# Two expert mixtures in one kernel: sorting each tile by expert on TensorE, scattering it as sub-blocks of four slots, and plain fp32 expert blocks

## The chip, the core and the metric
The kernel runs on one NeuronCore of one Trainium2 chip. Its five engines have queues of their own and meet at semaphores: TensorE (PE, its weight loads are shown as PEld), VectorE (DVE), ScalarE (ACT), GpSimd (POOL) and SyncE (SP). SP, ACT and POOL can issue DMA transfers; POOL alone issues indirect ones, whose row addresses come from a list. The metric is device time in microseconds (us), the median of several executions.

## The reference
The input has 32 images of 64 channels, 16x16. In order: a position term is added; a linear-attention block with a 5x5 depthwise convolution; then, on 8192 tokens of 64 channels, four residual blocks, each on the layer norm of the tokens: causal attention over the batch, a mixture of experts, a linear attention, and a second mixture of experts. The two mixtures are the part that the change touches. For one of them:

```
logits   = x @ gate_w + gate_b                 # 16 experts
top 2 of softmax(logits), their two shares scaled to a sum of 1
h        = silu(x @ w1[e]) * (x @ w2[e])       # 64 -> 128
y        = sum over the two experts e of share[e] * (h @ w3[e])   # 128 -> 64
t        = t + y
```

All of it is fp32 and dense in the reference. The kernel computes only the two chosen experts of each token.

## The kernel before
**Tiles and parts.** The tokens lie in SBUF as `X`, 64 tiles of 128 tokens by 64 channels. A mixture works in two parts of 32 tiles. Each part is *routed* (layer norm, gate, the two experts of each token, and a slot for each of its two copies), *scattered* (the tokens are written to slots in HBM, `XD`), run through the *experts* (units of two blocks of 256 slots, each block of one expert; 24 units a part, outputs to `YD` in HBM), *gathered* (the two outputs of each token back into SBUF, `GY`) and *combined* (each times its share, added to `X`).

**Routing** (`route_tensor`, `route_scalar`, `route_vector`). DVE and ACT normalise two groups of 16 tiles. ACT rounds a tile to fp32r (L1085) and DVE subtracts that from it (L1175), so a tile is 128 columns: a high half and a low half. PE turns each tile (L1006), ACT copies it out (L1091), and one fp32r product a tile gives the logits (L1012). DVE then runs a chain of dependent instructions over 32 tiles x 16 experts = 512 elements (L1190 to L1206), each waiting for the one before by a semaphore of its own. PE counts ranks with two products (L1021, L1022). DVE makes slots of them (L1215 to L1233), and the owner of each block (L1237 to L1241). Part 1 is routed right behind part 0; only then do PE, ACT and DVE go on to the experts.

**Scatter and gather** (`scatter`, L980; `gather`, L992). POOL issues one indirect DMA for each tile and each of its two choices, 64 a part each way, a row for each of 128 tokens. A scattered row has 128 floats, the high and the low half; a gathered one 64.

**Experts** (`sync`, `tensor`, `scalar`, `vector`). The loops are rolled in groups of four units. SP reads the experts of a unit from SBUF into registers (L964) and copies their weights `WR`, which stay in SBUF, into a buffer `wb` by DMA (L967). ACT issues the loads of slots (L1107) and the stores of outputs (L1128), rounds the weights (L1102) and the hidden values (L1124) to fp32r, copies the turned slots out of PSUM (L1113) and computes silu (L1118). DVE takes the low parts (L1249, L1262), the product of the two halves of the hidden layer (L1256) and adds the two halves of the output (L1272). PE makes four transposes (L1033), eight products with 256 columns (L1049) and eight with 128 columns (L1060) a unit. ACT may load the first slots of a part when all its scatters have landed.

**Where it stands in the program** (`build`). Mixture 1 is routed, scattered and run in `stage_mixture`, with the gather and the combination of its part 0; the gather of its part 1 runs on POOL in `stage_linear`, and DVE combines it there. `stage_linear` also routes and scatters part 0 of mixture 2, between its own two halves. A second `stage_mixture` routes part 1 and runs the experts of both parts and the gather of part 0. `stage_out` gathers part 1, combines both parts, turns the tokens back and stores the output. Between stages all engines meet at a barrier.

Of the kernel before, what the change touches and what calls it, by code (L numbers as in the profile page):

```python
# [16 lines left out]
F32 = mybir.dt.float32  # L17
# [7 lines left out]
P = 128  # L25
# [28 lines left out]
def stage_norm(nc, sem, A, K, Xc, xn, wqkv, brow, rows2, wproj, rowk, epsv):  # L54


    with ExitStack() as st:
# [29 lines left out]
        with nc.Block() as block:  # L87
            @block.sync
            def _(sp):
# [9 lines left out]
                for name in ("iota", "fill", "reset"):  # L99
                    sp.dma_start(K[name][:], A["k_" + name]).then_inc(later, 16)  # L100
                sp.dma_start(upper[:], A["k_upper"]).then_inc(later, 16)
                sp.wait_ge(later, 64)

            @block.gpsimd
            def _(pool):
# [5 lines left out]
                pool.wait_ge(later, 64)  # L111
# [299 lines left out]
def stage_attend(nc, sem, A, K, Xc, QKf, V, FM, wproj, X, WR, XD, zeros, zeroed, weights_in):  # L411

    with ExitStack() as st:
# [18 lines left out]
        with nc.Block() as block:  # L432
            @block.sync
            def _(sp):
# [7 lines left out]
                for part in range(PARTS):  # L442
                    rows = XD[part].rearrange("(p a b) c -> p a (b c)", p=P, b=4)
                    sp.dma_start(rows, zeros[:].unsqueeze(1).to_broadcast(rows.shape)).then_inc(zeroed, 16)
# [389 lines left out]
BS = 256  # L834
# [3 lines left out]
NU = -(-(2 * TH * P // BS + E - 1) // UNIT)  # L838
NBLK = NU * UNIT
WC = 2 * HID + C  # L840


class Mixture:

# [5 lines left out]
    def __init__(self, nc, sem, kept, A, K, X, L, WR, XD, YD, GY_last):  # L852
# [18 lines left out]
        self.scattered = sems(*(f"sc{h}" for h in range(PARTS)))
# [4 lines left out]
    def routing_room(self, st, tag, parts, ps, xm=None, sq=None, **lent):  # L876


        def sb(name, shape, dt=F32):
            if name in lent:  # L880
                return lent[name]
            return st.enter_context(self.nc.sbuf_tensor(self.L + tag + name, shape, dt))
        self.ps = ps
        self.ln.xm = sb("xm", [P, Q // PARTS, 2, 2 * C])[:] if xm is None else xm
        self.ln.sq = sb("sq", [P, 2, QG * 4 * C])[:] if sq is None else sq
        for part in parts:
            self.HL[part] = sb(f"hl{part}", [P, TH, 2, C])
        self.XS = sb("xs", [P, 4, 4 * P], F32R)
        self.lg, self.key, self.one1 = sb("lg", [P, TH, E]), sb("key", [P, TH, E]), sb("one1", [P, TH, E])
        self.tot, self.cum, self.off = sb("tot", [P, E, TH], F32R), sb("cum", [P, E, TH]), sb("off", [P, E, TH])  # L890
        self.nbk = sb("nbk", [P, E, TH * P // BS])
        self.blk = sb("blk", [P, 4, E])
        self.own = sb("own", [P, NBLK, E])
        self.ownf = sb("ownf", [P, NBLK])
        self.slotf = sb("slotf", [P, TH])

    def blocks_room(self, st, sem, outlives):
# [4 lines left out]
        def sems(*names):  # L902
# [3 lines left out]
        self.xb = sb("xb", [P, 4, 4, P])  # L906
        self.xt = sb("xt", [P, 2, UNIT * BS], F32R)
        self.wb = sb("wb", [P, 4, UNIT, WC])
        self.wr = sb("wr", [P, 4, 2, UNIT, WC], F32R)
        self.gate = sb("gate", [P, 2, UNIT * BS])  # L910
        self.hid = sb("hid", [P, 2, UNIT * BS])
        self.hh = sb("hh", [P, 2, UNIT * BS], F32R)
        self.hlo = sb("hlo", [P, 2, UNIT * BS], F32R)
        self.yb = sb("yb", [P, 4, 4 * C])
        self.own_v, = sems("ov")
        self.x_in, self.w_in, self.stored = (sems(*(f"{n}{j}" for j in range(4))) for n in ("xl", "wl", "ys"))
        self.turned, self.xt_out, self.up1, self.up2, self.down = sems("bt", "bx", "b1", "b2", "bd")
        self.w_hi, self.w_lo, self.silu, self.prod, self.h_hi, self.h_lo, self.y_out = sems(
            "wh", "wo", "si", "pr", "hh_", "ho", "yo")


    def free(self, eng, sem, part, n, depth):

        if isinstance(n, int) and n < depth:
            if part:
                eng.wait_ge(sem, part * NU)
        else:
            eng.wait_ge(sem, part * NU + n - depth + 1)

    def steps(self, eng, body):  # L930

        for n in range(8):
            body(n, n % 4, n // 4)
        last = (NU - 3) // 4
        with eng.Fori(2, last) as i:
            for j in range(4):
                body(i * 4 + j, j, i)
        for n in range(4 * last, NU):
            body(n, n % 4, n // 4)

    def filled(self, part, j, i):

        return 16 * (part * ((NU + 3 - j % 4) // 4) + i + j // 4 + 1)


    def unit_rows(self, t, n):

        rows = t.rearrange("(n b p s) c -> n p b (s c)", b=UNIT, p=P, s=BS // P)
        return rows[bass.ds(n, 1)].rearrange("n p b c -> p (n b) c")
# [7 lines left out]

    def sync(self, sp):
        for part in range(PARTS):
            def fetch(n, j, i):  # L960

                self.free(sp, self.w_lo, part, n, 4)
# [845 lines left out]
```

## Time and profile before
| | us |
|---|---|
| median of three runs | 1098.71 |
| lowest and highest run | 1096.27, 1105.03 |
| profiled execution, span from first to last instruction | 1099.1 |
| DVE busy (share of the span) | 698.3 (64%) |
| PE busy | 602.3 (55%) |
| POOL busy | 589.1 (54%) |
| ACT busy | 410.9 (37%) |

The profiled execution's own time is its span; no other figure was taken of it. Busy times of overlapping instructions are counted once. A share over the whole span is a mean over stages that have different limits, so the sections below read it by stage. TensorE's clock has two levels, 1.2 and 2.4 GHz; a granted clock of 0.50 in the profile is the lower one and 1.00 the higher. A matmul in plain fp32 stands in the trace as two records, each with a weight load of its own; one in fp32r, and a transpose, as one.

### The profile page before, as it was taken

Reading aid. Unit: us, or ns where it says so; the run is one execution under the profiler, and the core shown is the slowest. Engines: PE = TensorE matmul, PEld = TensorE weight load, DVE = VectorE, ACT = ScalarE, POOL = GpSimd, SP = SyncE. Lnnn points to the kernel's source line nnn. Section 1 sums busy time; section 2 is a strip of 40 time slices with the busy share of each in tenths; the row PEclk is TensorE's granted clock in tenths of the full one; section 3 lists DMA queues with packets and bytes.
Section 4 is the critical chain, followed back from the end, with each engine's and each line's share of the span. In section 5 each row is a group of like instructions: output and inputs, shape, how many; then the busy total and the mean of one; then the engine's idle time right before and its main releaser. Section 6 shows DMA issues by size and latency. Waiting matters only on the chain. (4 is left out here: it accounts for less than half of the span.)

```text
span 1099.1 us, 12315 instructions
## 1 busy us (share of the span) xinstructions
PE 602.3 (55%) x3397; PEld 478.4 (44%) x3397; DVE 698.3 (64%) x1125; ACT 410.9 (37%) x688; POOL 589.1 (54%) x558
## 2 busy tenths in 40 slices
PE   2789776213310588477279841598155884783000
PEld 2774773213310587477144431244044774772000
DVE  6482474686670598478877589775458893885111
ACT  1454225131300576467224232143135773771000
POOL 0242141420777778777477600677205777775775
PEclk9979887555555799699679865698557996996555
DMA  3000991000211698688261100011104985882211
GB/s 106 7 1 1 207 354 25 0 1 0 94 46 52 198 292 243 198 249 241 57 103 24 24 1 0 38 46 53 53 22 147 299 259 185 261 250 62 55 35 38
DMA packets 126199, 118.91 MB, mean 108 GB/s; under 512 B 24917, under 2 KB 111525, under 8 KB 126147
## 3 DMA queue, kind: packets, MB, share of 16 engines
q1 hardware_dynamic: 56104, 54.93, 16.5%
q10 hardware_dynamic: 53659, 38.16, 11.9%
q0 software_dynamic: 16384, 25.20, 8.4%
q8 instruction: 23, 0.38, 0.1%
q14 instruction: 29, 0.24, 0.1%
HBM read 42.73 MB, written 44.04 MB: 79 GB/s over the span
## 5 line engine op out<-in xcount | busy, mean ns | idle before, releaser
L980 POOL DMA_INDIRECT blocks_x<-L_ffnmhl,L_ffnslot x192 | 198.5, 1034 | 162.9 <-DVE L_ffnslot L1233 105.0
L992 POOL DMA_INDIRECT gy_last<-blocks_y,L_ffnslot x128 | 129.7, 1013 | 57.0 <-issue 38.4
L992 POOL DMA_INDIRECT L_ffngy<-blocks_y,L_ffnslot x128 | 128.1, 1001 | 39.0 <-issue 39.0
L1033 PE MATMUL L_ffnps<-ident,L_ffnxb 128*128 128x128 f32 x384 | 65.5, 300 | 128.3 <-DMA L_ffnxb<-blocks_x 118.6
L1249 DVE TENSOR_TENSOR L_ffnwr<-L_ffnwb,L_ffnwr 128x640 fp32r<-128x640 f32 x96 | 79.2, 826 | 69.7 <-ACT L_ffnwr L1102 68.9
L1049 PE MATMUL L_ffnps<-L_ffnxt,L_ffnwr 128*128 128x256 f32 x768 | 118.3, 299 | 3.0 <-ACT L_ffngate L1118 2.4
L980 POOL DMA_INDIRECT blocks_x<-L_ffnlhl,L_ffnslot x64 | 66.3, 1036 | 82.3 <-DVE L_ffnslot L1233 63.1
L1102 ACT CAST L_ffnwr<-L_ffnwb 128x640 fp32r<-128x640 f32 x96 | 69.8, 727 | 108.5 <-issue 86.5
L1033 PEld LDWEIGHTS L_ffnps<-ident,L_ffnxb 128*128 128x128 f32 x384 | 44.7, 151 | 138.7 <-issue 107.8
L1049 PEld LDWEIGHTS L_ffnps<-L_ffnxt,L_ffnwr 128*128 128x128 f32 x768 | 101.4, 197 | 4.5 <-issue 3.2
L1060 PE MATMUL L_ffnps<-L_ffnwr,L_ffnhlo 128*128 128x128 f32 x384 | 92.8, 280 | 0.0
L1060 PE MATMUL L_ffnps<-L_ffnwr,L_ffnhh 128*128 128x128 f32 x384 | 88.6, 268 | 6.6 <-DVE L_ffnhlo L1262 6.2
L1256 DVE TENSOR_TENSOR L_ffnhid<-L_ffngate,L_ffnps 128x512 f32<-128x512 f32 x96 | 65.5, 686 | 34.4 <-ACT L_ffngate L1118 31.6
L1060 PEld LDWEIGHTS L_ffnps<-L_ffnwr,L_ffnhh 128*128 128x128 f32 x384 | 74.7, 195 | 8.7 <-issue 6.9
L1537 ACT CAST l_vh<-l_vg 128x512 fp32r<-128x512 f32 x64 | 39.6, 619 | 98.2 <-DVE l_vg L1597 98.2
L1060 PEld LDWEIGHTS L_ffnps<-L_ffnwr,L_ffnhlo 128*128 128x128 f32 x384 | 75.0, 195 | 0.0
L1113 ACT CAST L_ffnxt<-L_ffnps 128x512 fp32r<-128x512 f32 x96 | 56.2, 585 | 48.3 <-PE L_ffnps L1033 40.8
L1472 PE MATMUL l_ps<-l_xT,l_wv 128*128 128x512 f32 x128 | 71.7, 652 | 1.2
L1006 PE MATMUL L_ffnps<-ident,L_ffnmhl 128*128 128x128 f32 x96 | 22.5, 428 | 90.0 <-DVE L_ffnmhl L1175 66.6
L1272 DVE TENSOR_REDUCE L_ffnyb<-L_ffnps 128x256 f32<-128x512 f32 x96 | 65.8, 685 | 3.7 <-PE L_ffnps L1060 3.5
L1597 DVE SCALAR_TENSOR_TENSOR l_vg<-l_ps,lw_bv,l_gain 128x512 f32<-128x512 f32 x64 | 48.0, 751 | 29.7 <-PE l_ps L1472 29.7
L1262 DVE TENSOR_TENSOR L_ffnhlo<-L_ffnhid,L_ffnhh 128x512 fp32r<-128x512 f32 x96 | 66.2, 689 | 0.4
(289 smaller groups left out, 1387.4 us busy)
## 6 DMA issues: line engine op xcount, KB each, us to landing
L_ffnwb<-WR SPq DMA_DIRECT2D x192, 160.0 KB, 3.4
L_ffnxb<-blocks_x ACTq DMA_DIRECT2D x96, 256.0 KB
blocks_x<-zeros SPq DMA_DIRECT2D x2, 6144.0 KB, 29.9
blocks_y<-L_ffnyb ACTq DMA_DIRECT2D x96, 128.0 KB
WR<-in_L_ffn_w SPq DMA_DIRECT2D x10, 512.0 KB, 11.0
blocks_x<-L_ffnmhl,L_ffnslot POOLq DMA_INDIRECT x192, 2.2
Xc<-in_x SPq DMA_DIRECT2D x4, 512.0 KB, 7.5
L_ffngy<-blocks_y,L_ffnslot POOLq DMA_INDIRECT x128
```

The source lines that it names most:

```text
L980: pool.indirect_dma_start(self.XD[part], bass.IndirectOffsetOnAxis(self.slot[:, part, k, t:t + 1], 0), self.HL[part][:, t].rearrange("p a ...
L992: pool.indirect_dma_start(self.GY[part][:, k, t], None, self.YD[part], bass.IndirectOffsetOnAxis(self.slot[:, part, k, t:t + 1], 0)).then_ ...
L1033: ins = pe.transpose(ps[:, j % 2, s * P:(s + 1) * P], self.xb[:, j % 4, s], K["ident"][:])
L1049: ins = pe.matmul(ps[:, bank + j % 2, slots], self.wr[:, j % 4, k, b, c0:c0 + HID], x[:, slots], start=(k == 0), stop=(k == 1))
L1060: ins = pe.matmul(o, h[:, j % 2, s * P:(s + 1) * P], self.wr[:, j % 4, :, s * P // BS, 2 * HID:WC], start=(k == 0), stop=(k == 1))
L1102: act.copy(self.wr[:, j % 4, 0], self.wb[:, j % 4]).then_inc(self.w_hi, 1)
L1113: act.copy(self.xt[:, j % 2], ps[:, j % 2, :]).then_inc(self.xt_out, 1)
L1249: dve.tensor_tensor(self.wr[:, j % 4, 1], self.wb[:, j % 4], self.wr[:, j % 4, 0].bitcast(F32), ALU.subtract).then_inc(self.w_lo, 1)
L1256: dve.tensor_tensor(self.hid[:, j % 2], self.gate[:, j % 2], ps[:, 4 + j % 2, :], ALU.mult).then_inc(self.prod, 1)
L1262: dve.tensor_tensor(self.hlo[:, j % 2], self.hid[:, j % 2], self.hh[:, j % 2].bitcast(F32), ALU.subtract).then_inc(self.h_lo, 1)
L1272: dve.tensor_reduce(self.yb[:, j % 4].rearrange("p (s c) -> p s c", c=C), y, AX.X, ALU.add).then_inc(self.y_out, 1)
L1472: pe.matmul(ps[:, n % 2, :], wv[:, h].rearrange("p a c -> p (a c)"), xT[:, BC * (k % KP):BC * (k % KP + 1)].rearrange("p b n -> p (b n)"), ...
```

## The change
- **Scatter by sub-blocks.** A sub-block is four slots of one expert, 4 x 64 floats, a row of 1 KB in `XD`. In each tile the 256 copies are sorted by expert, each expert's share padded to whole sub-blocks: at most 76 sub-blocks (304 slots) a tile.
- **The sort is done on chip.** For each tile ACT computes the distance of each of 304 slots from the middle of the token's two slots, DVE compares it with half their distance (a 0/1 matrix, `hot`), and PE multiplies four times: 76 columns of `hot` with the tile's 64 channels. ACT copies the rows of two tiles from PSUM to `xs`, a ring of 8 tiles. POOL issues one indirect DMA a tile, 76 rows, into `XD`; 32 a part.
- **Routing** keeps tokens in plain fp32: pairs of tiles are turned together, and the 32 gate products use 64 rows each. DVE's chain gets more steps: sub-blocks instead of slots, a place for each sub-block row (`place`), and gather addresses by bit operations, which follow the order in which units store.
- **Experts.** A unit is still two blocks of 256 slots, now 64 sub-blocks each, and there are 27 units a part. PE makes two transposes, eight plain fp32 products of 64 rows and 128 columns, and four plain fp32 products of 64 columns, whose `w3` is read from `WR` directly. The weights `w1` and `w2` are copied inside SBUF, one block by ACT and one by DVE. PE, ACT and DVE each read the experts into registers. SP issues the loads and the stores. The loops are unrolled over both parts of a mixture.
- A few constants are added, the zeroed part of `XD` is smaller, and `stage_linear` lends its rooms differently.

The core of the diff:

```diff
+SB = 4
+SBT = (2 * P + E * (SB - 1)) // SB
+TS = SBT * SB
 PARTS = 2
 TH = NT // PARTS
 UNIT = 2
-NU = -(-(2 * TH * P // BS + E - 1) // UNIT)
+BSB = P // UNIT
+BS = BSB * SB
+NU = -(-((TH * SBT + E * (BSB - 1)) // BSB) // UNIT)
 NBLK = NU * UNIT
+NSB = NBLK * BSB
+NX = 8
...
+    def landed(self, eng, part):
+        for j in range(NX):
+            eng.wait_ge(self.scattered[j], 16 * (part + 1) * (TH // NX))
...
     def scatter(self, pool, part):
-        for k in range(2):
-            pool.wait_ge(self.slotted, 2 * part + k + 1)
-            for t in range(TH):
-                pool.indirect_dma_start(self.XD[part], bass.IndirectOffsetOnAxis(self.slot[:, part, k, t:t + 1], 0),
-                                        self.HL[part][:, t].rearrange("p a c -> p (a c)"), None
-                                        ).then_inc(self.scattered[part], 16)
+        pool.wait_ge(self.placed, part + 1)
+        for i in range(TH):
+            t = part * TH + i
+            pool.wait_ge(self.xs_out, t // 2 + 1)
+            pool.indirect_dma_start(self.XD[part], bass.IndirectOffsetOnAxis(self.place[0:SBT, part, i:i + 1], 0),
+                                    self.xs[:, t % NX], None).then_inc(self.scattered[t % NX], 16)
...
     def route_tensor(self, pe, part, between=lambda: None):
+        for i in range(TH):
+            pe.wait_ge(self.tr_ev, 4 * part + i // 8 + 1)
+            half = slice(i % 2 * C, (i % 2 + 1) * C)
+            ins = pe.matmul(ps[:, 2 + i % 2, i // 2 * E:(i // 2 + 1) * E],
+                            self.XT[half, i // 8, i // 2 % 4 * P:(i // 2 % 4 + 1) * P], self.gw[half], start=True, stop=True)
...
+        for t in range(part * TH, (part + 1) * TH):
+            pe.wait_ge(self.hot_out, t + 1)
+            if t % 2 == 0 and t >= 4:
+                pe.wait_ge(self.xs_out, t // 2 - 1)
+            for s in range(SB):
+                c0 = t % 2 * SB * C + s * C
+                ins = pe.matmul(ps[0:SBT, 4 + t // 2 % 2, c0:c0 + C], self.hot[:, t % 4, s * SBT:(s + 1) * SBT],
+                                self.XN[part][:, t % TH], start=True, stop=True)
+            ins.then_inc(self.sorted, 1)
+        pe.wait_ge(self.xs_out, (part + 1) * TH // 2)
...
+    def stage(self, eng, engine, copy, n, b0, b1, done):
+        found = self.experts(eng, engine, n, b0, b1)
+        if n >= 3:
+            eng.wait_ge(self.up, n - 2)
+        for b in range(b0, b1):
+            ins = copy(self.wr[:, n % 3, b], self.WR[:, bass.ds(found[b - b0], 1), 0:2 * HID].rearrange("p a w -> p (a w)"))
+        ins.then_inc(done, 1)
...
+        def up(n):
+            pe.wait_ge(self.xc_out, n + 1)
+            pe.wait_ge(self.w_act, n + 1)
+            pe.wait_ge(self.w_dve, n + 1)
+            if n >= 2:
+                pe.wait_ge(self.prod, n - 1)
+            for b in range(UNIT):
+                for w in range(2):
+                    for half in range(2):
+                        rows = slice(half * C, (half + 1) * C)
+                        ins = pe.matmul(ps[:, 2 + n % 2 * 2 + half, w * BS + b * P:w * BS + (b + 1) * P],
+                                        self.wr[rows, n % 3, b, w * HID:(w + 1) * HID],
+                                        self.xc[rows, n % 2, :, b * BSB:(b + 1) * BSB], start=True, stop=True)
+            ins.then_inc(self.up, 1)
+        def down(n, found):
...
+            for b in range(UNIT):
+                for half in range(2):
+                    c0 = (2 * b + half) * C
+                    ins = pe.matmul(ps[:, 6 + n % 2, c0:c0 + C], self.hid[:, n % 2, b, half],
+                                    self.WR[:, bass.ds(found[b], 1), 2 * HID:WC], start=True, stop=True)
...
+        for n in range(-2, last):
+            if n + 2 < last:
+                found[n + 2] = self.experts(pe, mybir.EngineType.PE, n + 2, 0, UNIT)
+                turn(n + 2)
+            if 0 <= n + 1 < last:
+                up(n + 1)
+            if n >= 0:
+                down(n, found.pop(n))
...
     def route_scalar(self, act, part, between=lambda: None):
+        def rows(pair):
+            act.wait_ge(self.sorted, 2 * pair + 2)
+            for t in (2 * pair, 2 * pair + 1):
+                if t >= NX:
+                    act.wait_ge(self.scattered[t % NX], 16 * (t // NX))
+            act.copy(self.xs[:, 2 * pair % NX:2 * pair % NX + 2].rearrange("p t c -> p (t c)"), ps[0:SBT, 4 + pair % 2, :]
+                     ).then_inc(self.xs_out, 1)
+        act.wait_ge(self.chosen, part + 1)
+        for t in range(part * TH, (part + 1) * TH):
+            if t >= 4:
+                act.wait_ge(self.hot_out, t - 3)
+            act.activation(self.ab[:, t % 4], self.K["slots"][:], ACT.Abs, bias=self.mid[:, 0, t % TH:t % TH + 1]
+                           ).then_inc(self.apart, 1)
+            if t % 2 and t % TH > 2:
+                rows(t // 2 - 1)
+        rows((part + 1) * TH // 2 - 1)
...
     def route_vector(self, dve, then, part, between=lambda: None):
+        dve.tensor_scalar(self.place[:, part], sl[:, 2], K["iotap"][:], None, ALU.add).then_inc(self.placed, 1)
+        for t in range(part * TH, (part + 1) * TH):
+            dve.wait_ge(self.apart, t + 1)
+            if t >= 4:
+                dve.wait_ge(self.sorted, t - 3)
+            dve.tensor_scalar(self.hot[:, t % 4], self.ab[:, t % 4], mid[:, 1, t % TH:t % TH + 1], None, ALU.is_equal
+                              ).then_inc(self.hot_out, 1)
```

## Rows read from the trace of the kernel before

**Rows 1.** Windows: stretch, length, busy us of each engine, granted clock, DMA share, GB/s.

```profile
230.40:276.00 45.60, 15.04 (x66) 13.49 (x66) 31.23 (x49) 12.12 (x17) 0.11 (x1) 0.50 0.01 1
276.00:328.50 52.50, 15.01 (x66) 13.49 (x66) 37.50 (x60) 12.12 (x17) 40.92 (x39) 0.50 0.23 72
328.50:362.20 33.70, 0.00 (x0) 0.00 (x0) 0.00 (x0) 0.00 (x0) 25.76 (x27) 0.50 0.17 52
362.20:440.00 77.80, 61.26 (x480) 57.90 (x480) 63.32 (x96) 55.67 (x97) 60.44 (x57) 0.94 0.84 257
...
449.20:529.50 80.30, 62.02 (x480) 58.92 (x480) 63.43 (x97) 54.84 (x96) 61.41 (x62) 0.93 0.76 223
529.50:542.50 13.00, 0.00 (x0) 0.00 (x0) 11.00 (x17) 0.00 (x0) 1.87 (x2) 0.50 0.07 18
...
788.00:836.60 48.60, 17.41 (x77) 15.65 (x78) 33.80 (x54) 14.07 (x21) 3.03 (x3) 0.50 0.15 51
...
918.60:997.10 78.50, 61.03 (x480) 58.06 (x480) 63.59 (x96) 54.42 (x96) 60.08 (x61) 0.93 0.76 228
...
1007.80:1090.00 82.20, 7.72 (x28) 5.01 (x28) 18.81 (x28) 4.28 (x7) 63.00 (x64) 0.50 0.20 48
```

**Rows 2.** The page's costliest groups: busy us, mean ns, idle before, and its releaser.

```profile
L980 POOL DMA_INDIRECT blocks_x<-L_ffnmhl,L_ffnslot x192 | 198.5, 1034 | 162.9 <-DVE L_ffnslot L1233 105.0
L992 POOL DMA_INDIRECT gy_last<-blocks_y,L_ffnslot x128 | 129.7, 1013 | 57.0 <-issue 38.4
...
L1049 PE MATMUL L_ffnps<-L_ffnxt,L_ffnwr 128*128 128x256 f32 x768 | 118.3, 299 | 3.0 <-ACT L_ffngate L1118 2.4
...
L1060 PE MATMUL L_ffnps<-L_ffnwr,L_ffnhh 128*128 128x128 f32 x384 | 88.6, 268 | 6.6 <-DVE L_ffnhlo L1262 6.2
L1256 DVE TENSOR_TENSOR L_ffnhid<-L_ffngate,L_ffnps 128x512 f32<-128x512 f32 x96 | 65.5, 686 | 34.4 <-ACT L_ffngate L1118 31.6
```

**Rows 3.** Timeline of POOL: start, length, instruction, idle before it.

```profile
359.95 0.97 POOL L980 DMA_INDIRECT blocks_x<-L_ffnmhl,L_ffnslot  x1 [0.30 <-issue]
```

**Rows 4.** Timeline of DVE in the routing of part 0, mixture 1.

```profile
240.96 2.42 DVE L1175 TENSOR_TENSOR L_ffnmhl<-L_ffngy,L_ffnmhl 128x1024 f32<-128x1024 f32 x2
...
256.08 0.69 DVE L1190 TENSOR_TENSOR L_ffnmlg<-L_ffnps,L_ffngb 128x512 f32<-128x512 f32 x1 [12.42 <-PE L_ffnps L1012]
256.81 0.69 DVE L1192 TENSOR_TENSOR L_ffnmlg<-L_ffnmlg,L_ffnps 128x512 f32<-128x512 f32 x1
...
268.00 1.22 DVE L1215 TENSOR_TENSOR_SCAN L_ffnmcum<-reset,L_ffnps 128x512 f32<-128x512 f32 x1 [0.74 <-PE L_ffnps L1022]
...
279.39 1.21 DVE L627 TENSOR_REDUCE L_ffns<-X 128x16 f32<-128x1024 f32 x1
```

**Rows 5.** Timeline of PE and its weight loads: runs of one instruction, their count.

```profile
16.01 4.43 PE L154 MATMUL n_ps<-n_taps,n_selx 25*80 25x8 f32 x32
...
189.76 2.42 PEld L774 LDWEIGHTS p_ps<-p_sw,p_qt 128*128 128x128 f32 x21 [0.24 <-issue]
...
242.23 3.76 PE L1006 MATMUL L_ffnps<-ident,L_ffnmhl 128*128 128x128 f32 x16 [42.16 <-DVE L_ffnmhl L1175]
245.64 3.58 PE L1012 MATMUL L_ffnps<-L_ffngwr,L_ffnmxs 128*128 128x32 f32 x16
...
698.52 3.49 PEld L1461 LDWEIGHTS l_ps<-l_sx,l_wq 128*128 128x128 f32 x16 [14.50 <-issue]
```

**Rows 6.** Groups of instructions by line, columns as in rows 2.

```profile
L546 DVE TENSOR_TENSOR X<-a_ps,a_bp 128x256 f32<-128x256 f32 x16 | 6.6, 416 | 2.1 <-PE a_ps L501 2.1
...
L142 ACT ACTIVATE xn<-Xc,n_nmr,n_rs 128x256 f32<-128x256 f32 x8 | 4.0, 588 | 4.0 <-DVE n_nmr L220 4.0
```

**Rows 7.** The page's DMA issues: count, median us from issue to landing.

```profile
blocks_x<-L_ffnmhl,L_ffnslot POOLq DMA_INDIRECT x192, 2.2
```

**Rows 8.** Timeline of DVE, a copy inside SBUF.

```profile
556.03 0.29 DVE L1577 CAST l_pw<-lw_praw 128x256 fp32r<-128x256 f32 x1
```

**Rows 9.** L964 on SP: ns minimum, median and maximum, first and last start.

```profile
L964 SPq TENSOR_LOAD <-L_ffnowner x96: 469/805/1912, 279.6 to 979.5; - x96
```

More of the change, by code:

```diff
@@ L905, in blocks_room @@
                    for h in range(PARTS - 1)] + self.GY[-1:]
[L906 to L914, printed above, removed]
-        self.own_v, = sems("ov")
[L916 to L949, printed above, removed]
+        self.xb = sb("xb", [P, 4, SB * C])
+        self.xc = sb("xc", [P, 2, 2, P])
+        self.wr = sb("wr", [P, 3, UNIT, 2 * HID])
+        self.gate = sb("gate", [P, 2, 2, BS])
+        self.hid = sb("hid", [P, 2, UNIT, 2, P])
+        self.yb = sb("yb", [P, 4, SB * C])
+        self.own_v, = sems("ov")
+        self.x_in, self.stored = (sems(*(f"{n}{j}" for j in range(4))) for n in ("xl", "ys"))
+        self.w_act, self.w_dve = sems("wa", "wv")
+        self.turned, self.xc_out, self.up, self.silu, self.prod, self.down, self.y_out = sems(
+            "bt", "bx", "bu", "si", "pr", "bd", "yo")
     def load_gate(self, sp):
@@ new lines, in silu @@
+        def silu(n):
+            act.wait_ge(self.up, n + 1)
+            if n >= 2:
+                act.wait_ge(self.prod, n - 1)
+            bank = 2 + n % 2 * 2
+            act.activation(self.gate[:, n % 2], ps[:, bank:bank + 2, 0:BS], ACT.Silu).then_inc(self.silu, 1)
+        last = PARTS * NU
+        for n in range(-2, last):
+            if n + 2 < last:
+                tokens(n + 2)
+                self.stage(act, mybir.EngineType.Activation, act.copy, n + 2, 0, UNIT // 2, self.w_act)
+            if 0 <= n + 1 < last:
+                silu(n + 1)
@@ L1205, in route_vector @@
                                               op0=ALU.mult, op1=ALU.add))
[L1206 removed]
+        dve.tensor_tensor(self.tot[:], one1[:], key[:], ALU.add).then_inc(self.counted, 1)
+        dve.wait_ge(self.ranked, part + 1)
+        flat = "p t e -> p (t e)"
+        rank, count = (ps[:, 6 + k, :].rearrange("p (t e) -> p t e", e=E) for k in range(2))
+        pn, lcs, gbase = self.pn, self.lcs, self.gb_
+        first, delta = self.first, self.delta
@@ L1295, in combine, with weights @@
+        def weights(n):
+            self.stage(dve, mybir.EngineType.DVE, dve.tensor_copy, n, UNIT // 2, UNIT, self.w_dve)
+        last = PARTS * NU
+        for n in range(2):
+            weights(n)
+        product(0)
+        for n in range(last):
+            if n + 2 < last:
+                weights(n + 2)
+            if n + 1 < last:
+                product(n + 1)
+            result(n)
     def combine(self, dve, then, part):
```

471 lines of the change are left out of this document (199 added, 272 removed).

## The prediction
> **What bounds the kernel now.** I first cut the span at the stage borders [rows 1]. Up to 230 us the change touches nothing on the path. Mixture 1 then runs in five steps: routing part 0 (DVE busy 31.2 of 45.6 us), routing part 1 beside the first scatters, 33.7 us in which only POOL works, and two expert stretches of about 80 us. In the expert stretches DVE is busy 63.3 us over 24 units, so 2.64 us a unit; PE has 61.3. What is to be seen: POOL's queue decides when part 0 may start, DVE and PE together set the units. At the other end 63 more POOL transfers fill the 82.2 us before the last 9. The costly groups [rows 2] give POOL 1.03 us per transfer and 0.30 us between two [rows 3], 1.27 in most cases.
>
> **The terms.** I name a = what one routing of a part gets longer on DVE, and p = the time of one expert unit. Four routings and 4 x 24 units are in the program; after the change there are 27 units a part (2432 sub-blocks + 16 x 63, in blocks of 64, in pairs), so 54 a mixture.
>
> *Routing, up to the counts.* Gone are the fp32r split of tokens (two DVE instructions over 1024 elements, 2.4 us of DVE, and their ACT copies) and one of two bias additions (0.72) [rows 4]; the count is written untransposed (0.3). PE turns pairs of tiles: 16 transposes instead of 32, at 0.22 us each [rows 5] 3.5 us less. But the 32 gate products become plain fp32, which issues two weight loads: L1461, plain fp32 at 1.2 GHz, shows 0.21 us a record [rows 5], so 64 x 0.213 = 13.6 against 7.1. Together 0 in a mixture, -4 in the linear stage, where PE is not waited for.
>
> *Routing, behind the counts.* Now 11.4 us pass from L1215 (268.0) to the next part's L627 (279.4) [rows 4]. A dependent DVE instruction over 512 elements costs 0.72 us [rows 4]. After: 10 of these, a scan (1.25), 5 small ones (0.2) and two transposed writes until both slots of a token are known: 10. Then `place`: a scan, 8 over 512 and 3 small: 8. Behind the sort loop owners over 864 elements (2.1), goff and 4 over 512, bit work and the share: 8.
>
> *The sort loop* stands between them, in DVE's own order, 32 tiles. DVE compares 304 columns (0.38, from 0.42 for 256 [rows 6]). ACT makes the distance (under 0.59, what 256 columns cost [rows 6]) and a copy of 512 columns for each pair (0.6): 0.80 us a tile. PE makes 4 fp32 products with 76 stationary columns, 8 records; with 80 columns a record (L154) takes 0.134 [rows 5], so 1.07 us a tile, or 0.9 by the 0.112 of L774. POOL: no row shows a transfer of 76 rows. In proportion to rows 0.97 x 76/128 + 0.30 = 0.88; as a fixed cost 1.27. L980 moves 512 B a row and L992 256 B at the same price, which doesn't tell the two apart; I take 1.1. The ring holds 8 tiles, so ACT's copy of tile t waits until tile t-8 has landed (2.2 us [rows 7]); behind that wait stand ACT's next distances, and DVE waits for them. First transfer 3.5 us after `place`, tile 19 landed 20 x 1.1 + 2.2 later, 1.8 for the last copy, distances and compare: 29.5 us. Without the ring (ACT's pace) 23; at 1.27 it is 33. a = 10 + 8 + 29.5 + 8 - 11.4 = **44** (38 to 48).
> The row of 2.2 us is for 128 rows. The Trainium skill (DMA: Bandwidth & Descriptors, "Why a DMA increments its semaphore by 16 and not by 1") says that a transfer is split over the largest number of engines up to 16 that divides its outer count; 76 rows would get 4 engines, 19 rows each instead of 8. By that the landing would be 3 us later, once a routing, and the sum 12 us more; no row here shows it.
>
> *Expert units.* PE: 2 transposes, 8 products of 128 columns from 64 rows, 4 products of 64 columns. Plain fp32 is two records a product, and at 2.4 GHz a record with 128 stationary columns costs 0.112 us even when only 2 columns move (L774) [rows 5]. So 2 x 0.11 + 16 x 0.112 + 8 x 0.112 = 2.9; with 0.1 for hand-overs p = **3.0**. Before, one fp32r record did each product (L1049, L1060: 16 a unit [rows 2]). DVE falls to a weight copy (0.29 [rows 8]), the product (0.69 [rows 2]) and a copy of 256 columns out of PSUM (0.42 [rows 6]): 1.4, 1.26 with the overlap now seen. ACT has about the same. But each of PE, ACT and DVE now reads expert numbers from memory for each unit: on SP that load takes 0.47 to 1.91, median 0.81 us [rows 9]. DVE and ACT come to 2.1 to 2.4, under PE. On PE I hide it behind queued products; uncovered it costs 0.8 to 0.9. SP loses its 192 weight transfers and gets x loads and y stores (one order, 4 deep): 128 KB each, about 1.1 us of issue a unit, hidden. DMA share falls from 0.84 [rows 1]. That is cover, no gain: DMA was not last.
>
> *Waits that go and come.* POOL's 64 transfers a part become 32, so the 33.7 us of POOL alone and the 9 us gap ahead of part 1's experts go (440.0 to 449.2). But `mix.vector` follows both routings in DVE's order, so the experts start at 328.5 + 2a = 416.5 where they started at 362.2: that order is late next. The gathers stay (64 a part, 82 us) and part 0's can start only when its units are stored.
>
> **The sum**, against the profiled span of 1099.1:
> Mixture 1: start 416.5, 8 us to the first result (estimate: silu table, two weight copies, one unit's chain), 53 x 3.0, combine 11.6 (16 x 0.72), 1.5: 596.6 against 542.5, +54. POOL's side: 416.5 + 8 + 26 x 3.0 + 2.5 + 82 + 7 = 594, just under.
> Linear stage: a - 4 = +40. It has one routing, and DVE goes on to part 1 behind it; the scatter stays hidden.
> Mixture 2: from 787.7: 49 + 44 routing, 8 + 159 + 3 experts, 7 to the last gathers (997.1 to 1007.8, less 3.6 of POOL), 82.3, 9: 361 against 311, +50. Part 0's gathers are hidden behind the experts.
> Sum **1243 us**. As a formula: 749 + 4a + 106p while the units set the end, 909 + 4a + 52p while POOL's gathers behind part 0 do (p under 3.0). The span equals the median of 1098.7 within 0.4 us, so the sum stands for the median. The constants (four more DMAs in the first stage) and smaller zeroing lie beside 200 us of other work: 0.
>
> **Rivals.**
> 1. *The two halves run side by side on PE* (products that use 64 rows each, into different banks). Price: up products 0.9 instead of 1.8, p down to DVE's and ACT's 2.4, gates 7 us shorter in three routings: 909 + 176 - 20 + 125 = **1190**; with the loop at ACT's pace 1165. For it: the halves touch different rows and banks. Against it: every record in the rows takes its weight-load time, which is the bound. The Trainium skill (TensorEngine Tiling (Array Packing), "Key Properties") says that tiles can load weights and multiply in parallel, but that a change of tiling mode drains PE; this is its rule, and no row shows a half-height product.
> 2. *PE pays for its two register loads each unit*: p = 3.9, 749 + 176 + 413 = **1338**; at half of that 1290. For it: 0.81 us in [rows 9], in the order ahead of each turn. Against: the instructions before it are queued work of 0.9 us.
> 3. *Only DVE's own instructions count* (the fast side): the loop at 0.38 x 32 = 12, a = 27, and p = 1.26: 909 + 108 + 66 = **1083**. It decides from 4a + 52p under 190. Against: ACT's 0.80 a tile and PE's 24 weight loads a unit would have to vanish.
>
> **Numbers.** Forecast (p 2.8 to 3.3, 1220 to 1275) 0.48, rival 1 0.32, rival 2 0.14, rival 3 0.03, something within 1% by several small surprises 0.03. The range reaches from rival 1 with its cheap loop to rival 2 at two thirds: 1165 to 1315. A measurement of this kernel tells about 1% from no change. Faster 0.03, same 0.03, slower 0.94.
>
> **What would show it.** In the profile after: DVE from the count products to the next routing 55 us (step a); waits of ACT's copy for a landed transfer in the loop; POOL's pitch between 0.88 and 1.27; experts of mixture 1 starting near 416, with no gap between the parts; PE over 90% busy in units of 3.0 us with weight loads back to back (rival 1: two streams that overlap, 2.4; rival 2: gaps of 0.8 before each turn); last gathers starting at once behind the experts. I am wrong if routing grows by less than 25 us a part, or if a unit takes under 2 us.

## The result: 1202.55 us, 9.6% slower, inside the range and nearer to rival 1 than to the forecast
The changed kernel takes 1202.55 us (median of four runs, 1201.72 to 1211.44) against 1100.75 for the kernel before beside it: ratio 1.0962, 95% interval 1.0908 to 1.1015 (the two medians by themselves give 1.0925, inside it). Its profiled execution took 1202.7 with a span of 1200.9. The forecast was 1243 (range 1165 to 1315); rival 1 gave 1190.

Where the 101.8 us between the two spans lie, by the start of each stage (the layer norm's first reduction on DVE):

| stretch | before | after | more | forecast |
|---|---|---|---|---|
| mixture 1 | 312.2 | 348.6 | +36.4 | +54 |
| linear stage | 245.0 | 281.7 | +36.7 | +40 |
| mixture 2 to the end | 311.5 | 340.3 | +28.8 | +50 |

The +36.7 of the linear stage looks like the forecast met; it is two larger figures. DVE's one routing there takes 83.5 us (695.6 to 779.1) where it took 33.9 (662.3 to 696.1), so 49.6 more. The stretch ahead of it is 3.0 shorter, and the one behind it 9.9. That 9.9 stood at the stage's end, where DVE waited at the barrier. POOL's last of 64 transfers ended at 777.6 in the kernel before, 1 us after DVE's own work; of the changed kernel's 32 the last ended at 784.6, long before the barrier. Before, then after:

```profile
776.59 0.97 POOL L980 DMA_INDIRECT blocks_x<-L_ffnlhl,L_ffnslot  x1 [0.30 <-issue]
787.65 1.22 DVE L627 TENSOR_REDUCE L_ffns<-X 128x16 f32<-128x1024 f32 x1 [11.10 <-PEq L1707]
```
```profile
860.40 0.19 DVE L1161 COPY L_ffnmdelta<-dump 128x32 f32<-128x32 f32 x1 [0.96 <-PEq L1696]
```

**Windows of the changed kernel** (start and end, length, busy us of PE, PEld, DVE, ACT, POOL, granted clock, DMA share, GB/s), which answer to [rows 1]:

```profile
230.40:278.00 47.60, 11.98 (x82) 10.40 (x82) 35.30 (x57) 9.55 (x15) 0.00 (x0) 0.50 0.01 1
278.00:317.00 39.00, 30.42 (x256) 28.24 (x256) 14.48 (x35) 21.04 (x43) 27.64 (x24) 0.63 0.18 47
...
425.00:475.00 50.00, 50.00 (x560) 43.90 (x557) 28.04 (x65) 29.19 (x65) 0.00 (x0) 1.00 0.37 112
475.00:545.00 70.00, 70.00 (x778) 61.47 (x776) 39.78 (x89) 40.40 (x89) 41.99 (x45) 1.00 0.47 131
```

In the sort loop (second row) PE is busy 30.4 of 39 us, POOL 27.6, ACT 21, DVE 14.5. POOL's share misleads: it starts at 282.4, and from there it issues one transfer after the other with 0.30 us between two. So POOL is the engine that never waits, and the others stop for it through the ring. In the experts PE is busy all the time at the higher clock, where it shared the bound with DVE before.

**DVE through one routing**, against [rows 4]:

```profile
259.16 0.69 DVE L1187 TENSOR_TENSOR L_ffnmtot<-L_ffnmone,L_ffnmkey 128x512 fp32r<-128x512 f32 x1
261.17 0.69 DVE L1194 TENSOR_SCALAR L_ffnmpn<-L_ffnps 128x512 f32<-128x512 f32 x1 [1.31 <-PE L_ffnps L1015]
...
269.83 1.22 DVE L1214 TENSOR_TENSOR_SCAN L_ffnmcum<-reset,L_ffnmpe 128x512 f32<-128x512 f32 x1
...
277.98 1.24 DVE L1235 TENSOR_SCALAR L_ffnmhot<-L_ffnmab,L_ffnmmid 128x304 f32<-128x304 f32 x4
...
315.48 1.04 DVE L1239 TENSOR_TENSOR L_ffnmown<-L_ffnmblk,iota 128x864 f32<-128x864 f32 x1
...
323.52 1.22 DVE L627 TENSOR_REDUCE L_ffns<-X 128x16 f32<-128x1024 f32 x1
```

The starts give each term: the counts back from PE at 261.2 (268.0 before [rows 4]), slots known at 269.8, place at 278.0, end of the loop at 315.5, next part at 323.5. From 230.3 to 323.5 are 93.2 us where it was 49.0: a = 44.2.

**One expert unit in its steady state**, all of PE's work between two products of the hidden layer on DVE, 2.35 us apart:

```profile
499.34 0.69 DVE L1269 TENSOR_TENSOR L_ffnhid<-L_ffngate,L_ffnps 128x512 f32<-128x512 f32 x1 [0.91 <-ACT L_ffngate L1139]
499.86 0.97 PEld L1067 LDWEIGHTS L_ffnps<-L_ffnxc,L_ffnwr 64*128 64x128 f32 x16 [0.17 <-issue]
...
500.95 0.97 PEld L1080 LDWEIGHTS L_ffnps<-WR,L_ffnhid 128*128 128x128 f32 x8
...
501.78 0.26 PEld L1053 LDWEIGHTS L_ffnps<-ident,L_ffnxb 128*128 128x128 f32 x2
```

Sixteen records from 64 rows take as long as eight from 128 rows: 0.061 us each against 0.121. The forecast had priced both at 0.112 [rows 5].

**The sort loop, where the ring is full** (one pair of tiles of 2.9 us):

```profile
301.37 1.13 POOL L974 DMA_INDIRECT blocks_x<-L_ffnmxs,L_ffnplace  x1 [0.30 <-issue]
301.90 0.58 ACT L1113 COPY L_ffnmxs<-L_ffnps 76x512 f32<-76x512 f32 x1 [1.55 <-DMA blocks_x<-L_ffnmxs,L_ffnplace]
302.38 0.99 ACT L1119 ACTIVATE L_ffnmab<-slots,L_ffnmmid 128x304 f32<-128x304 f32 x2
302.80 1.13 POOL L974 DMA_INDIRECT blocks_x<-L_ffnmxs,L_ffnplace  x1 [0.30 <-ACT L_ffnmxs L1113]
302.96 1.09 DVE L1235 TENSOR_SCALAR L_ffnmhot<-L_ffnmab,L_ffnmmid 128x304 f32<-128x304 f32 x2 [2.20 <-ACT L_ffnmab L1119]
```

ACT's copy waits for a landed transfer, its two distances stand behind it, and DVE waits 2.20 us for those. The pace of all this is POOL's: two transfers of 1.43 us are the 2.9 us of a pair. The transfer costs POOL 1.13 + 0.30 = 1.43 us, more than the 1.27 of a transfer of 128 rows [rows 3]. The page's line on landing, against [rows 7]:

```profile
blocks_x<-L_ffnmxs,L_ffnplace POOLq DMA_INDIRECT x96, 3.3
```

### The profile page after: what moved, and what is told of

Same layout as the page of the kernel before. It is cut to its first block and busy times, and to the rows that moved or that the text cites. A ratio compares the mean times of both kernels' runs of the same rounds, so it can differ in the third digit from the quotient of the medians.

```text
span 1200.9 us, 16769 instructions
## 1 busy us (share of the span) xinstructions
PE 724.6 (60%) x5373; PEld 570.3 (47%) x5373; DVE 677.8 (56%) x1275; ACT 416.7 (35%) x796; POOL 464.8 (39%) x430
## 5 line engine op out<-in xcount | busy, mean ns | idle before, releaser
L974 POOL DMA_INDIRECT blocks_x<-L_ffnmxs,L_ffnplace x96 | 111.5, 1162 | 255.3 <-ACT L_ffnmxs L1113 176.5
L1022 PE MATMUL L_ffnps<-L_ffnmxm,L_ffnmhot 128*76 128x64 f32 x768 | 91.9, 301 | 76.4 <-DVE L_ffnmhot L1235 76.2
L1067 PE MATMUL L_ffnps<-L_ffnxc,L_ffnwr 64*128 64x128 f32 x1728 | 128.7, 290 | 3.4 <-DVE L_ffnwr L1041 3.4
L1022 PEld LDWEIGHTS L_ffnps<-L_ffnmxm,L_ffnmhot 128*76 128x76 f32 x768 | 84.8, 211 | 85.1 <-DVE L_ffnmhot L1235 84.9
L1080 PE MATMUL L_ffnps<-WR,L_ffnhid 128*128 x864 | 119.3, 281 | 1.2 <-DVE L_ffnhid L1269 1.2
L1067 PEld LDWEIGHTS L_ffnps<-L_ffnxc,L_ffnwr 64*128 64x128 f32 x1728 | 107.9, 192 | 22.1 <-issue 20.2
L1080 PEld LDWEIGHTS L_ffnps<-WR,L_ffnhid 128*128 128x128 f32 x864 | 104.5, 191 | 14.3 <-issue 1.4
L1139 ACT ACTIVATE L_ffngate<-L_ffnps 128x512 f32<-128x512 f32 x108 | 64.5, 597 | 12.8 <-PE L_ffnps L1067 7.4
L1475 PE MATMUL l_ps<-l_vh,l_pw 128*128 128x512 f32 x64 | 61.7, 963 | 0.0
L1119 ACT ACTIVATE L_ffnmab<-slots,L_ffnmmid 128x304 f32<-128x304 f32 x96 | 47.0, 541 | 33.1 <-DVE L_ffnmmid L1211 33.1
```

The lines of the kernel that those rows point to most:

```text
L974: pool.indirect_dma_start(self.XD[part], bass.IndirectOffsetOnAxis(self.place[0:SBT, part, i:i + 1], 0), self.xs[:, t % NX], None).then_in ...
L1022: ins = pe.matmul(ps[0:SBT, 4 + t // 2 % 2, c0:c0 + C], self.hot[:, t % 4, s * SBT:(s + 1) * SBT], self.XN[part][:, t % TH], start=True, s ...
L1067: ins = pe.matmul(ps[:, 2 + n % 2 * 2 + half, w * BS + b * P:w * BS + (b + 1) * P], self.wr[rows, n % 3, b, w * HID:(w + 1) * HID], self.x ...
L1080: ins = pe.matmul(ps[:, 6 + n % 2, c0:c0 + C], self.hid[:, n % 2, b, half], self.WR[:, bass.ds(found[b], 1), 2 * HID:WC], start=True, stop ...
L1119: act.activation(self.ab[:, t % 4], self.K["slots"][:], ACT.Abs, bias=self.mid[:, 0, t % TH:t % TH + 1]).then_inc(self.apart, 1)
L1139: act.activation(self.gate[:, n % 2], ps[:, bank:bank + 2, 0:BS], ACT.Silu).then_inc(self.silu, 1)
```

## The experiments
Line numbers are each kernel's own. Where no interval is given, the verdict rests on stretches of the trace.

### What sets the unit: products on one half of the rows
```diff
-                        rows = slice(half * C, (half + 1) * C)
+                        rows = slice(0, C)
...
-            half = slice(i % 2 * C, (i % 2 + 1) * C)
+            half = slice(0, C)
```


> All products of 64 rows (up products of the experts and gate products) use rows 0 to 63; the odd slots of every pair are left out of the computation, rows 0 to 63 stand in for them. Theory A, two neighbouring products on different row halves run side by side: without a partner on the other half a record takes its full 0.112 us at 2.4 GHz and 0.21 at 1.2, the 16 records of a unit's up products take 1.8 us instead of 0.97, the unit goes from 2.35 to 3.2 us, the 64 gate records from 7.0 to 13.6 us, and the span from 1201 to about 1290. Rival B, a record of 64 rows simply costs half of one of 128 rows: unit 2.35, gates 7.0, span 1201 as before the edit.

Measured: 1576.2 us (about 1290 was expected). The gate products, at 1.2 GHz, in the changed kernel and then in this one:

```profile
243.24 7.01 PE L1007 MATMUL L_ffnps<-L_ffngw,L_ffnmxt 64*128 64x16 f32 x64
```
```profile
242.63 13.83 PE L1007 MATMUL L_ffnps<-L_ffngw,L_ffnmxt 64*128 64x16 f32 x64
...
521.81 3.49 PEld L1067 LDWEIGHTS L_ffnps<-L_ffnxc,L_ffnwr 64*128 64x128 f32 x16 [0.33 <-issue]
...
440.00:740.00 300.00, 300.00 (x1294) 272.24 (x1293) 70.42 (x150) 68.50 (x150) 60.55 (x64) 0.50 0.18 51
```

The same 64 records take 13.8 us instead of 7.0, as theory A had it; a record of 64 rows is no cheaper by itself (0.218 us at 1.2 GHz). Two neighbours on different halves are. But the kernel lost 373 us, not 90: the last row, a window of the experts, shows PE busy for all of 300 us at a granted clock of 0.50. A unit takes 6.0 us, in both mixtures. That second effect was in no expectation.

The same products in another order, with nothing left out:
```diff
-            for b in range(UNIT):
-                for w in range(2):
-                    for half in range(2):
+            for half in range(2):
+                for b in range(UNIT):
+                    for w in range(2):
```


> The eight up products of a unit in another order: the four of rows 0 to 63 first, then the four of rows 64 to 127; nothing is left out. Theory A with a need for neighbours (products overlap only with the next one in the queue): the 16 records take 1.8 us instead of 0.97, less one overlap, unit about 3.1, span about 1270. A variant in which PE looks further ahead, and rival B (half height is half price): unit 2.35, span 1201.

Measured: 1478.6 us (about 1270 was expected, or 1201). Weight loads and a window of this kernel, then the loads of a unit at the same clock of 0.50 with the halves alternating (from the experiment with fixed experts, below, where they are line 1066):

```profile
521.37 2.80 PEld L1067 LDWEIGHTS L_ffnps<-L_ffnxc,L_ffnwr 64*128 64x128 f32 x16 [0.33 <-issue]
...
420.00:690.00 270.00, 270.00 (x1316) 242.16 (x1316) 71.54 (x152) 69.35 (x152) 60.71 (x64) 0.50 0.20 57
```
```profile
437.25 1.79 PEld L1066 LDWEIGHTS L_ffnps<-L_ffnxc,L_ffnwr 64*128 64x128 f32 x16 [0.33 <-issue]
```

At one clock: 1.79 us alternating, 2.80 in groups of four, 3.49 all on one half. So the overlap is between products that stand close in the queue, with some of it left at the border between the groups. How far PE reaches there is not shown; 0.69 us are saved (3.49 - 2.80), the time of three records. Here too the clock stayed low. A unit takes 5.35 us (from the load at 521.37 to the next unit's at 526.72): 3.0 more than 2.35, of which 1.0 is the overlap and 2.0 the clock, since the alternating unit takes 4.33 at 0.50. The order of eight products costs 276 us.

Full height in the same place:
```diff
-                        rows = slice(half * C, (half + 1) * C)
+                        rows = slice(0, 2 * C)
```


> Each up product uses all 128 rows (both slots of a pair are mixed, so the separate halves are left out of the computation); same number of products, records and columns. Forecast's price, a full-height record costs 0.112 us at 2.4 GHz: 16 records 1.8 us, unit 3.2, units set the ends, span 1201 + 2 x 46 less what POOL's gathers hid, about 1270, if TensorE gets its higher clock. If the higher clock is not granted, as with the same rows and the halves apart, the unit is 6.0 us and the span about 1570. Theory on the clock: those two kernels kept PE busy all the time and yet stayed at 1.2 GHz; if it is the half-used array that keeps the clock low, this kernel gets 2.4 GHz; if it is something else in one-by-one fp32 products, it stays at 1.2.

Measured: 1231.8 us, units of 2.85 us:

```profile
500.71 1.87 PEld L1067 LDWEIGHTS L_ffnps<-L_ffnxc,L_ffnwr 128*128 128x128 f32 x16
...
425.00:570.00 145.00, 145.00 (x1325) 145.00 (x1324) 64.73 (x152) 69.34 (x152) 51.64 (x55) 1.00 0.37 105
```

This is the forecast's price of a record, met: 16 records in 1.87 (1.79 was said). The unit is 2.85, under the 3.0 of the forecast and the 3.2 expected of this run, whose 1270 us is missed by 38. The run also bears on the clock. The profile shows PE busy without a pause in all these expert windows; at full height the clock was 1.00, with halves alternating 1.00, with one half at a time 0.50. That half the array stands idle then is the reading I hold likeliest, but only the association is shown, and alternating halves can run at 0.50 too, for the first 39 us in the next experiment. The idle 0.17 us that the changed kernel shows ahead of its half-height products is absent here, so it belongs to the change between heights. The Trainium skill (TensorEngine Tiling (Array Packing), "Key Properties") says both that tiles load weights and multiply in parallel and that a change of mode drains PE. These rows agree with both. From start to start, the 16 records take 1.09 us alternating (499.86 to 500.95) and 1.79 at full height (500.71 to 502.50), and the two transposes ahead of them 0.43 and 0.22: 0.70 gained, 0.21 given back, which is the 0.50 between the units.

### Are the register reads hidden?
```diff
-        _, found = self.nc.values_load_multi_w_load_instructions(owners, engines=[engine], min_val=0, max_val=E - 1)
-        return found
+        return [(n * UNIT + b) % E for b in range(b0, b1)]
```


> PE, ACT and DVE take the expert numbers as constants of the program and read none from memory; the true experts of the blocks are left out. Theory: the reads are hidden behind queued work, so the unit stays at 2.35 us (2.30 at the least) and the span at 1201 (1195 to 1201). Rival: the 0.17 us that PE idles before the up products and part of the turn are the read's; then the unit falls to about 2.15 and the span, whose end hangs on 52 units, by 10 us to 1190.

Measured: most units take 2.35 us with the reads and without. They are hidden, and rival 2 of the prediction falls. The kernel was yet slower, 1219.2 us (1195 to 1201 was expected). Some units take 2.5 to 3.4 us; two of them (at 481 and 547 us) wait 0.4 and 0.7 us for the load of their slots. And nine units at the start of mixture 1 ran at the lower clock, 4.33 us each, 17.8 us in all:

```profile
418.00:459.00 41.00, 41.00 (x252) 35.45 (x249) 12.65 (x29) 12.06 (x28) 3.54 (x4) 0.50 0.20 61
462.00:520.00 58.00, 57.00 (x629) 49.68 (x627) 29.52 (x73) 30.58 (x72) 9.93 (x11) 1.00 0.39 114
```

What keeps the clock low for these nine is not shown. Single times of these kernels differ by 10 to 20 us, and the clock is the likely reason: of the four executions with 80 rows, below, the two of 1184.0 and 1188.9 us of span have a mean granted clock of 0.758, those of 1201.6 and 1205.9 have 0.742 and 0.751. So the loop and the unit are judged by their own stretches.

### The sort loop: POOL's pitch, the landing, the ring
```diff
-SBT = (2 * P + E * (SB - 1)) // SB
+SBT = 80
...
-NU = -(-((TH * SBT + E * (BSB - 1)) // BSB) // UNIT)
+NU = -(-((TH * 76 + E * (BSB - 1)) // BSB) // UNIT)
```


> Each tile's transfer has 80 rows instead of 76 (4 more rows of the unused area, 320 compared slots instead of 304), units unchanged. Theory, the number of DMA engines that share a transfer follows from a divisor of the row count (76: 4 engines, 80: 16): landing falls from 3.3 to about 2.3 us, POOL's pitch from 1.43 to 1.27 or below, the loop from 37.6 to about 32.5 us, and the span by 4 x 4.5 = 18 us to 1183. Rival, the transfer costs POOL by the bytes of a row (1 KB against 256 or 512 B): pitch 1.43 or a little more, loop 37.6 to 39, span 1201 to 1206.

Measured: ratio to the kernel before 1.0922, interval 1.0844 to 1.1001; the profiled execution took 1185.8, span 1184.0. Landing, a POOL transfer and the loop of mixture 1's first part:

```profile
blocks_x<-L_ffnmxs,L_ffnplace POOLq DMA_INDIRECT x96, 2.3
...
294.73 0.93 POOL L974 DMA_INDIRECT blocks_x<-L_ffnmxs,L_ffnplace  x1 [0.30 <-issue]
...
275.30:308.10 32.80, 27.18 (x242) 25.66 (x242) 12.37 (x34) 20.63 (x42) 21.63 (x23) 0.71 0.20 56
```

Four more rows make the transfer cheaper: 1.22 us instead of 1.43, landed after 2.3 instead of 3.3, loop 32.8 instead of 37.5 (32.5 was expected), span 1184.0 (1183). Bytes per row are the same in both, so they are not the cause. The Trainium skill (DMA: Bandwidth & Descriptors, "Why a DMA increments its semaphore by 16 and not by 1") splits a transfer over the largest number of engines up to 16 that divides its rows: 4 for 76, 16 for 80. The two rows fit that rule in sign; the 3 us that I had drawn from it were 1.0. No view here shows how many engines took part, and no third row count was run, so the reason stays open. The four runs (1186 to 1208) overlap with those of the changed kernel (1202 to 1211); the gain is shown in the loops, not in the time.

The ring alone, in the three routings of the mixture stages; `NXL` is the linear stage's:
```diff
-NX = 8
+NX = 16
+NXL = 8
```


> The ring of sorted tiles holds 16 tiles instead of 8 in the three routings of the two mixture stages; in the linear stage it stays at 8. Theory, the loop hangs on landed transfers through the ring: with 16 it hangs on them only up to tile 11 (3.5 + 12 x 1.43 + 3.3 + 1.8 = 26 us), and PE's pace of about 0.75 us a tile at 2.4 GHz and 1.05 at 1.2 is next: loop 26 to 34 us instead of 37.6 in those three, 37.6 as before in the linear stage, span 1201 less 3 x 4 to 3 x 11: 1168 to 1190. Rival, DVE's or PE's own pace sets the loop and the ring waits only stand beside it: 37.6 everywhere, 1201.

Measured: 1168.4 us, span 1166.6 (1168 to 1190 was expected). The four loops in order, the third being the linear stage's:

```profile
277.80:304.30 26.50, 22.24 (x248) 20.45 (x249) 12.51 (x34) 20.01 (x42) 17.58 (x16) 0.89 0.17 43
359.50:385.50 26.00, 22.68 (x249) 20.77 (x250) 14.29 (x34) 20.14 (x42) 17.18 (x16) 0.89 0.17 44
709.90:747.40 37.50, 29.56 (x248) 27.45 (x249) 13.70 (x34) 20.44 (x42) 26.26 (x24) 0.64 0.18 47
881.10:907.10 26.00, 23.07 (x253) 21.19 (x254) 14.28 (x34) 20.21 (x42) 17.20 (x16) 0.89 0.17 44
```

Each loop with 16 is 11 us shorter, the one with 8 is not, and 3 x 11.3 = 34 is the span's whole difference (1200.9 to 1166.6). So the ring's depth set the length of the loop, at POOL's pace: with 8 the last comparison stands behind 20 landed transfers, with 16 behind 12, and 8 x 1.43 = 11.4. With 16, POOL goes on with its transfers while DVE is done. Where PE no longer waits as long, its clock is granted at 0.89 instead of 0.63, so the ring's wait had also slowed PE.

Both edits:


> Both edits: 80 rows a transfer and a ring of 16 in the mixture stages. Theory: POOL's side of the loop falls to 3.5 + 12 x 1.22 + 2.3 + 1.8 = 22 us, so nothing but PE's and ACT's pace is left: 25 us at 2.4 GHz, 34 at 1.2, in three routings, and 32.8 in the linear stage; span 1184 less 0 to 3 x 8: 1160 to 1184. Rival (the ring is not what is left with 80 rows): loop 32.8 everywhere, 1184.

Measured: 1174.0 us (1160 to 1184 was expected); the first mixture loop and the linear stage's:

```profile
275.60:300.40 24.80, 22.78 (x250) 21.00 (x250) 12.63 (x34) 20.88 (x43) 15.48 (x17) 0.90 0.18 52
709.30:741.80 32.50, 23.85 (x249) 22.39 (x249) 12.90 (x34) 20.59 (x42) 21.48 (x23) 0.87 0.20 57
```

The loops are 24.8 and 32.5 (25 and 32.8 were expected). Six units of mixture 2 ran at the lower clock (4.33 us each, 12 us), which is more than the 5.6 us by which the time is above that with the ring alone. PE and ACT are busy 22.8 and 20.9 of 24.8. Between 283 and 292 us ACT doesn't pause, 1.44 us a pair of tiles, while PE waits for DVE and DVE for ACT: ACT's pace is what the loop is left with.

### The second half of the change alone
Plain fp32 tokens, gates and expert blocks of the change, with the scatter and the slots of the kernel before (`place` holds the slots, `pl` is its part; the sort loops of PE, ACT and DVE are gone):
```diff
-            pool.wait_ge(self.xs_out, t // 2 + 1)
-            pool.indirect_dma_start(self.XD[part], bass.IndirectOffsetOnAxis(self.place[0:SBT, part, i:i + 1], 0),
-                                    self.xs[:, t % NX], None).then_inc(self.scattered[t % NX], 16)
+                pool.indirect_dma_start(self.XD[part], bass.IndirectOffsetOnAxis(self.place[:, part, k, t:t + 1], 0),
+                                        self.XN[part][:, t], None).then_inc(self.scattered[part], 16)
...
+            dve.tensor_copy(self.place[:, part, k], self.slotf[:, k]).then_inc(self.placed, 1)
...
+        dve.tensor_scalar(bits[:, 1], pl, 2, 7, ALU.bitwise_and, ALU.logical_shift_left)
+        dve.tensor_scalar(bits[:, 2], pl, 7, 2, ALU.logical_shift_right, ALU.bitwise_and)
...
```


> The second half of the change alone: plain fp32 tokens, gates and expert blocks as after the change, but the tokens are scattered by slot as before it, 64 transfers of 128 rows a part, now of 64 floats, and a unit's slots are read back as rows of four; no sort, 24 units a part. Theory A, POOL's transfers are then the path of both mixtures (scatter, scatter, gather: 192 x 1.27 us behind the first slot), and the faster units are hidden: each of the three stages gains only what its routing gets shorter, 5 to 7 us: 1099 - 19 = 1080. Rival B, the units set the ends as well: 24 x 2 x 0.3 us less in each mixture on top, about 1052. Rival C: the sort was not what cost time but the units were; then about 1150 or more.

Measured: ratio 0.9996, interval 0.9964 to 1.0028; 1098.5 us. It beats the changed kernel by 104 us, so rival C is out and the sort carries the loss. Theory A (1080) missed by 18 us. The reason stands on POOL, and on PE at the same moment:

```profile
434.17 0.97 POOL L969 DMA_INDIRECT blocks_x<-L_ffnmxm,L_ffnplace  x1 [0.30 <-issue]
450.34 0.98 POOL L980 DMA_INDIRECT L_ffngy<-blocks_y,L_ffnslot  x1 [15.21 <-DMA blocks_y<-L_ffnyb]
...
438.49 0.66 PE L1039 MATMUL L_ffnps<-ident,L_ffnxb 128*128 128x128 f32 x2 [24.45 <-DMA L_ffnxb<-blocks_x]
```

The change had joined the two parts into one loop. PE asks for the first slots of part 1 before it ends part 0, and SP stores four units late behind the same loads. Those slots wait for part 1's last scatter. So part 0's outputs were held back, and POOL, which sets the end, stood still for 15.2 and 15.3 us in the two mixtures. In the changed kernel this wait costs nothing: there all scatters have landed by then.

Each engine finishes part 0 first (PE's loop; those of ACT, DVE and SP alike):
```diff
-        last = PARTS * NU
-        for n in range(-2, last):
+        for first in range(0, PARTS * NU, NU):
+            last = first + NU
+            for n in range(first - 2, last):
```


> The direct scatter of the run before, with one wait moved: SP, PE, ACT and DVE finish the 24 units of part 0, stores too, before anything of part 1 is asked for. In the run before, PE and SP had the load of part 1's first slots, which waits for its last scatter, in front of part 0's last two units and last four stores, so POOL's gather of part 0 began at 450.3 instead of behind the last scatter at 436, and at 917.9 instead of 904. Theory: both gathers start 14 us earlier and the time falls by 28 us: 1070 (1066 to 1076), 2.5% under the kernel before. Rival: the units' restart (4 to 8 us a part, and TensorE's lower clock in the first four) lies on the path and takes the gain back: 1090 or more.

Measured: 1066.0 us, ratio 0.9709, interval 0.968 to 0.9737. The gather follows the last scatter at once:

```profile
434.69 0.97 POOL L970 DMA_INDIRECT blocks_x<-L_ffnmxm,L_ffnplace  x1 [0.30 <-issue]
435.96 0.98 POOL L981 DMA_INDIRECT L_ffngy<-blocks_y,L_ffnslot  x1 [0.30 <-issue]
```

This version beats both kernels: 2.9% under the one before and 11% under the changed one (1066 to 1076 was expected). Which of its remaining parts gives the 2.9%, routing or units, was not run apart.

## Why the prediction was right in its sign and range, and where its size was off
**Routing, a = 44 (38 to 48): right in sum, by two errors that cancel.** Measured 44.2 and 44.3 in mixture 1 and 40.4 in mixture 2; the linear stage grew by 36.7, where a - 4 was said, which counts as 40.7. By its parts in mixture 1:

| term | forecast | measured |
|---|---|---|
| up to the counts | 0 | -6.6 |
| counts to slots | 10 | 8.6 |
| place | 8 | 8.2 |
| sort loop | 29.5 | 37.5 |
| tail | 8 | 8.0 |
| replaced | -11.4 | -11.4 |

The gates were priced at 0.213 us a record and took 0.11, because the halves overlap. The loop was put at a pitch of 1.1 and a landing of 2.2; it had 1.43 and 3.3. With these the forecast's own line gives 3.5 + 20 x 1.43 + 3.3 + 1.8 = 37.2. The step that failed is the bound on the transfer of 76 rows: "0.88 in proportion to rows, 1.27 as a fixed cost" left no room for a transfer with fewer rows that costs more. The mechanism named there (ACT's copy behind the ring, DVE behind ACT) is the one the trace and the ring of 16 show.

In the linear stage a step of the text was wrong and luck hid it. "The scatter stays hidden" had it that POOL's transfers were under other work; in the kernel before they were not, or not to the end. DVE waited 11.1 us at the stage's end, released 10.1 us after POOL's last transfer, and 0.96 us after the change. The same 10.1 us lie there in both kernels with the direct scatter (770.9 to 781.0, 757.1 to 767.2); what passes in them no view shows. Without this gain of 10 the stage would have grown by 46.7, not 40: the gates' overlap, which cancels the dearer loop in a mixture, is worth nothing where PE is not waited for.

**Units, p = 3.0: the step that failed, and it carries the miss.** Measured 2.35. The text took the row of 0.112 us as the bound for every record and gave rival 1, two halves side by side, 0.32. The experiment with one half for all products and the one in another order show rival 1's mechanism; full height gives 2.85, close to the forecast's sum. Rival 1 had DVE and ACT set its 2.4, and they did not: DVE waits 0.91 us for ACT in each unit and ACT for PE, while PE is busy in all of it. By rival 1's own price PE would have needed about 2.1 (2.9 - 0.9 + 0.1); the rest lies at the changes of height.

**What follows from p.** Under 3.0 the end hangs on POOL's gathers behind part 0, 909 + 4a + 52p. With the measured sum of a (169.6) and 2.35 that is 1200.8; the span is 1200.9. As the four a are read from the stages themselves, this tests the path and the constant, not a. The edit at full height moves p by 0.5 and the span by 29.1, where 52 x 0.5 = 26. Rival 1 said 1190: the size of its unit and its gates were right, its loop 8 us short in each routing. Of these 32 us only about 14 reach its sum (its a add up to 156, the measured ones to 169.6): 10 come back at the barrier of the linear stage, 6 from the shorter chain to the slots, and 3 in mixture 2, whose logits came sooner.

**Start of the experts at 416.5:** 416.7 in the trace, and no gap between the parts. **Rival 2** (register reads on PE): no effect on the unit. **Rival 3**, the fast side: DVE busy 14.5 us in a loop of 39 and 2.35 a unit instead of 1.26 rule it out. **Landing by engines**, priced beside the sum at 12 us: 1 us a landing, and a pitch that it had not named.

**Cover.** The 33.7 us of POOL alone and the gap between the parts did go, as said. They went because part 0's experts start 54.5 us later, so nothing was gained.

## What to carry to other kernels
Price a chain through a ring by its slowest link and the time of a landing, and try the ring's depth first: it was worth 34 us here and cost a few lines and room for eight more tiles. Where products use half of the rows, order them so that neighbours use different halves, and look at the granted clock after every change of that order. When two parts are joined into one software pipeline, ask what the prefetch of the second waits for, and who stands behind it. Before work is called hidden, look at what the barrier behind it waited for. Taking the joined loop apart was worth 3% and turned an edit without gain into the best version.

## What was not expected of the hardware
- With full-height products or alternating halves the granted clock was 1.00 for nearly all units; with products on one half, or on one half after the other, it was 0.50 in windows of 300 and 270 us in which PE was never idle, and the units were as long in the second mixture. A unit went from 2.35 to 6.0 us, of which 1.7 are lost overlap at that clock (3.49 against 1.79). The cause is not shown.
- The barrier at the end of the linear stage was passed 10.1 us after POOL's last scatter, in all three kernels that scatter 64 times there.
- An indirect transfer of 76 rows cost POOL more than one of 80 (1.13 against 0.92 us) and landed 1 us later.
- The first units of an expert stretch may run at the lower clock, 4.33 us instead of 2.35: none in the changed kernel's profile, nine with fixed experts, six with ring and rows changed, four behind each pause of the direct scatter, eight in mixture 2 of its drained version.
